# Softmax attention of one sequence per core: strips 31 and 30 of the scores kept on chip, transposed by TensorE; column maxima folded a chunk later; first loads on another queue; order of the last second layers

## The edit

Strips 31 and 30 of the scores are written by ScalarE straight into `eB[0]` and `eB[1]` (16 further slots of the ring), still stored to scratch, but not loaded back as rows. Strip 30 is transposed by TensorE inside the first strip's matmuls (`P_PACK_IN`), and `ptrans(1)` goes. The column maxima are folded one step later, through two PSUM banks in turns, the last two folds inside the first strip. The loads of strips 1 to 3 of the order are issued by the sync queue; the residuals of the first two by GpSimd's queue, with semaphores of their own. VectorE does the first subtractions and the first half's statistics in another order. The total of the weight's scale is taken two groups later, and the first LayerNorms are reordered. At the end the second layer of strip 29 of the order moves behind the last strip's matmuls, that of strip 30 behind the last transposes, and the last output is stored in halves.

```diff
-SLOT += [(8, 9, 10, 11, 0, 1, 2, 3)[i % 8] for i in range(N_SC - N_EARLY)]
+SLOT += [12 + cc for cc in range(NCH)] + [20 + cc for cc in range(NCH)]
+SLOT += [(8, 9, 10, 11, 0, 1, 2, 3)[i % 8] for i in range(2 * NCH)]
...
 P_PACK_AT = {(28, 3): 0, (28, 4): 1, (28, 5): 2, (28, 6): 3}
+P_PACK_IN = {(0, 20): 4, (0, 26): 5, (1, 0): 6, (1, 6): 7}
...
+TOTAL_AT = score_groups(4)[2]
...
+        ering += [eB[k][:, i * 512:(i + 1) * 512]
+                  for k in range(2) for i in range(NCH)]
...
+        def load(eng, t):                 # moved out of scalar_program; t = 0 is gone
...
+            if t >= 2:
+                eng.dma_start(eB[k][:, 0:n],
+                              es_d[I * P:(I + 1) * P, 0:n]).then_inc(
+                                  d_row[k], 16)
+            if t >= 1:
+                eng.dma_start(
+                    eB[k][:, n:S].rearrange("p (j x) -> p j x", x=P),
+                    es_d[(I + 1) * P:S, I * P:(I + 1) * P].rearrange(
+                        "(j p) x -> p j x", p=P)).then_inc(d_col[k], 16)
...
         def gpsimd_program(eng):
...
+            eng.wait_ge(p_er, SIDX[(28, 6)] + 1)
+            for t in range(2):
+                I = ORD[t]
+                eng.dma_start(xres[t][:, :],
+                              x_d[I * P:(I + 1) * P, :]).then_inc(d_rs0[t], 16)
...
         def vector_program(eng):
...
-                if g == (29, 0):
+                if g == (28, 1):
                     fold(1, 30, 31)
                     spread_negm(1)
-                if I == 28 and cc >= 1:
-                    fold(cc + 1, 4 * cc - 4, 4 * cc)
-                if g == (28, 5):
-                    sub(1)
+                if I == 28 and cc >= 2:
+                    fold(cc, 4 * cc - 8, 4 * cc - 4)
+            fold(8, 24, 28)
             fold(9, 28, 30)
             spread_negm(2)
...
-            for t in range(NST):
-                if t >= 1:
-                    out1_half(t - 1, 1)
-                    ln2_moments(t - 1)
-                if 1 <= t < NST - 2:
-                    sub(t + 2)
...
-                if t == 0:
-                    sub(2)
...
+            rl(0)
+            copy_row(1)
+            sub(1)
+            spread_negm(3)
+            copy_row(2)
+            out1_half(0, 0)
+            ln2_stats(0, 0)
+            sub(2)
+            for t in range(1, NST):
+                out1_half(t - 1, 1)
+                ln2_stats(t - 1, 1)
+                if t + 2 < NST:
+                    copy_row(t + 2)
+                    sub(t + 2)
+                ln2_apply(t - 1)
+                rl(t)
+                out1_half(t, 0)
+                ln2_stats(t, 0)
...
         def scalar_program(eng):
...
             def exp_row(t):
...
-                eng.wait_ge(d_row[t % 3], row_no(t))
+                if t < 2:
+                    eng.wait_ge(a_er, SIDX[(I, 7)] + 1)
+                    eng.wait_ge(v_diag, DIAG_NO[(I, 7)])
+                else:
+                    eng.wait_ge(d_row[t % 3], row_no(t))
...
-                        if g == (30, 2):
-                            load(0)
-                        if g == (28, 0):
-                            load(1)
                         if g == (28, 1):
                             exp_row(0)
-                        if g == (28, 3):
-                            load(2)
                         if g == (28, 5):
                             exp_row(1)
-                            load(3)
-                        if g == (28, 6):
-                            exp_col(1)
+            exp_col(1)
+            for k in range(4, 8):
+                p_pack_out(k)
...
         def tensor_program(eng):
...
-                    eng.wait_ge(v_fold, k - 1)
+                    eng.wait_ge(v_fold, k - 2)
                 eng.wait_ge(v_cm, CM_NO[last])
+                bk = bank[6 + k % 2]
...
-                    if g == SCALE_AT:
+                    if g == TOTAL_AT:
                         eng.wait_ge(v_tot, 2)
...
-                        if g == (29, 0):
+                        if g == (28, 1):
                             fold(1, 30, 31, (30, 7))
-                        if g[0] == 28 and g[1] >= 1:
-                            fold(g[1] + 1, 4 * g[1] - 4, 4 * g[1],
-                                 (28, g[1] - 1))
-                        if g == (28, 2):
-                            negm_rows(1)
-            fold(9, 28, 30, (29, 7))
+                        if g[0] == 28 and g[1] >= 2:
+                            k = g[1]
+                            fold(k, 4 * k - 8, 4 * k - 4, (28, k - 2))
...
+                        if t == 0:
+                            if (nb, pos) == (0, 2):
+                                fold(8, 24, 28, (28, 6))
+                            if (nb, pos) == (0, 6):
+                                fold(9, 28, 30, (29, 7))
+                            if (nb, pos) == (0, 16):
+                                negm_rows(1)
+                            if (nb, pos) == (1, 4):
+                                negm_rows(2)
...
+                        if t == 0 and (nb, pos) in P_PACK_IN:
+                            p_pack(P_PACK_IN[nb, pos])
...
-                    if nb == 0 and t >= 2:
+                    if nb == 0 and 2 <= t < LAST:
                         second(t - 2)
+            second(LAST - 2)
+            pack("o", 31)
             second(LAST - 1)
-            pack("o", 31)
             second(LAST)
...
         def sync_program(eng):
...
-            ptrans(1)
-            res_load(0)
+            for t in range(1, 4):
+                load(eng, t)
...
-            out_store(LAST)
+            for nb in range(2):
+                eng.wait_ge(v_fin, half_no(LAST, nb))
+                eng.dma_start(
+                    out_d[I * P:(I + 1) * P, nb * 512:(nb + 1) * 512],
+                    outb[LAST % 2][:, nb * 512:(nb + 1) * 512]).then_inc(
+                        d_last[nb], 16)
```

More of the change, by code:

```diff
@@ L245, in build_nc @@
         d_b = sem("d_b")
-        d_er = [sem(f"d_er{i}") for i in range(12)]
+        d_er = [sem(f"d_er{i}") for i in range(28)]
         d_lt = [sem(f"d_lt{i}") for i in range(3)]
@@ L254, in build_nc @@
         d_res = [sem(f"d_res{i}") for i in range(2)]
+        d_rs0 = [sem(f"d_rs0{i}") for i in range(2)]
         d_out = [sem(f"d_out{i}") for i in range(2)]
+        d_last = [sem(f"d_last{i}") for i in range(2)]
         d_pt = [sem(f"d_pt{i}") for i in range(2)]
@@ L310, in row_no @@
         def row_no(t):
-            return 16 * (t // 3 + 1)
+            return 16 * (t // 3 + (1 if t % 3 == 2 else 0))
         def col_no(t):
@@ L319, in pt_no @@
         def pt_no(t):
-            return two_no(t) - (0 if t % 2 else 16)
+            return 16 * (t // 2)
         def er_dst(g):
             return ering[SLOT[SIDX[g]]][:, 0:width(*g)]
+        def load(eng, t):
+            I = ORD[t]
+            k = t % 3
+            n = (I + 1) * P
+            if t >= 3:
+                eng.wait_ge(a_row, t - 2)
+                if t >= 4:
+                    eng.wait_ge(a_col, t - 3)
+            upto = N_SC - 1
+            if t == 1:
+                upto = SIDX[(31, 7)]
+            elif t == 2:
+                eng.wait_ge(p_er, SIDX[(28, 3)] + 1)
+                upto = SIDX[(28, 0)]
+            elif t == 3:
+                upto = SIDX[(28, 0)]
+            if t <= 4:
+                for i in newest(upto):
+                    eng.wait_ge(d_er[SLOT[i]], er_no(i))
+            if t == 1:
+                eng.wait_ge(v_ap, NST)
+                for s in range(29, 32):
+                    eng.wait_ge(d_lt[s % 3], lt_no(s))
+            if t >= 2:
[7 more added lines that the diff above has]
+                        "(j p) x -> p j x", p=P)).then_inc(d_col[k], 16)
         def gpsimd_program(eng):
@@ L483, in fold @@
                 eng.reduce_max(rm3[:, a:b, 8],
-                               MC[:, 0:(b - a) * P].rearrange(
+                               bank[6 + k % 2][:, 0:(b - a) * P].rearrange(
                                    "p (i x) -> p i x", x=P),
@@ L497, in spread_negm, with copy_row @@
                                   ALU.add).then_inc(v_tmp, 1)
+            def copy_row(t):
+                eng.wait_ge(p_mr, t)
+                eng.tensor_copy(mrow[:, :], MB[:, 0:P]).then_inc(v_mc, 1)
             def sub(t):
@@ L503, in sub @@
                     "p (j x) -> p j x", x=P)
-                eng.wait_ge(p_mr, t)
-                eng.tensor_copy(mrow[:, :], MB[:, 0:P]).then_inc(v_mc, 1)
                 eng.wait_ge(v_mc, t)
@@ L556, in vector_program @@
             ln_apply(5)
+            ln_stats(6)
+            ln_stats(7)
             s0 = score_groups(0)
@@ L559, in vector_program @@
             score(s0[1])
-            ln_stats(6)
-            ln_stats(7)
-            score(s0[2])
             ln_apply(6)
             ln_apply(7)
+            score(s0[2])
             score(s0[3])
@@ L615, in out1_half @@
```

(113 more changed lines are left out.)

5 lines of the change are left out of this document (2 added, 3 removed).

## The program it belongs to

```python
def ln(x):  return (x - mean(x)) / sqrt(var(x) + 1e-5)          # over the last axis

f = einsum('bsd,hd->bsh', ln(x), W) + b                          # project
e = einsum('bih,bjh->bij', f, f) + clip(|i - j|, 0, 10) * 0.01   # symmetric scores
x = x + einsum('bij,bjh->bih', softmax(e), f)                    # f is key and value too
scale = max(mean(|wf|), 1e-5);  q = clip(round(wf / scale), -1, 1)
x = x + einsum('bsi,oi->bso', ln(x), q * scale)
```

## Where the time went without the edit

| | |
|---|---|
| time before, median of 3 | 983.23 us (982.23 to 992.05) |
| profiled execution, its own time | 986.48 us |
| span of its slowest core (core 3) | 984.9 us |
| spans of the other seven cores | 959.7 to 967.0 us |
| PE busy on core 3 | 934.4 us (95%) |
| DVE busy on core 3 | 569.8 us (58%) |
| ACT busy on core 3 | 313.7 us (32%) |
| POOL busy on core 3 | 281.7 us (29%) |
| core 3, 400 to 440 us: PE busy, granted clock | 20.34 us of 40, 0.74 |
| core 4, 400 to 440 us: PE busy, granted clock | 33.85 us of 40, 0.91 |

### Its profile

How to read it: one execution, slowest core, us unless ns; L and a number is a source line. 1 busy time by engine, 2 the same in 40 slices (tenths; PEclk the granted TensorE clock), 3 DMA queues, 4 the chain that set the end, 5 groups by cost and what they waited for, 6 DMA issues and landing times.

```text
span 984.9 us, 15162 instructions; the slowest of 8 cores (959.7 to 984.9 us)
## 1 busy us (share of the span) xinstructions
PE 934.4 (95%) x4668; PEld 452.7 (46%) x4668; DVE 569.8 (58%) x909; ACT 313.7 (32%) x481; POOL 281.7 (29%) x304
## 2 busy tenths in 40 slices
PE   7989998999999998379999999999999999999997
PEld 6754443444444444134444444444444444444443
DVE  6676675979784675083455355454655546455432
ACT  4645553343433443032222231321322223132200
POOL 5111120313131221043303323442533424344210
PEclk9999999999999998789999999999999999999999
DMA  9589997989977489986999899999998988988331
GB/s 275 180 226 213 257 265 212 272 230 249 192 208 151 141 289 266 124 238 177 243 215 229 227 220 213 235 234 223 223 236 210 237 224 226 230 211 192 102 82 64
DMA packets 250270, 207.83 MB, mean 211 GB/s; under 512 B 157648, under 2 KB 221520, under 8 KB 247888
## 3 DMA queue, kind: packets, MB, share of 16 engines
q1 hardware_dynamic: 170848, 105.15, 49.0%
q10 hardware_dynamic: 68592, 67.11, 26.2%
q0 software_dynamic: 10752, 34.61, 10.9%
HBM read 115.35 MB, written 53.48 MB: 171 GB/s over the span
## 4 chain that ended last, share of the span: by engine, by line
PE 85%; DMA 5%; DVE 3%; SPq 2%; issue 2%; ACT 1%; POOL 1%; DVEq 0%; ACTq 0%; POOLq 0%
PE pb L1120 42%; PE pb L966 21%; PE pb L1034 11%; PE pb L949 10%; DMA xres<-x 3%; SPq L1194 2%; DMA ln1T<-lnb 1%; DMA xb<-x 1%; POOL acc L370 1%; DVE st L403 1%; DVE st L404 0%; POOL acc L383 0%; DVE eB L509 0%; DVE lnb L422 0%; PE pb L927 0%
## 5 line engine op out<-in xcount | busy, mean ns | idle before, releaser
L1120 PE MATMUL pb<-f,pTb 128*128 128x512 bf16 x1024 | 231.8, 382 | 16.1 <-DMA pTb<-p 16.1
L966 PE MATMUL pb<-fT 128*128 128x512 bf16 (+3 forms) x1152 | 233.8, 363 | 1.0 <-ACT fT L725 1.0
L1120 PE MATMUL pb<-f,pTa 128*128 128x512 bf16 x1024 | 232.1, 383 | 0.0
L618 DVE SCALAR_TENSOR_TENSOR o<-pb,st,xres 128x512 f32<-128x512 f32 x64 | 48.1, 751 | 229.5 <-PE pb L1120 191.7
L966 PEld LDWEIGHTS pb<-fT 128*128 128x128 bf16 x1152 | 110.3, 98 | 117.7 <-issue 3.8
L1120 PEld LDWEIGHTS pb<-f,pTb 128*128 128x128 bf16 x1024 | 101.0, 100 | 135.4 <-issue 20.0
L349 POOL DMA_DIRECT2D escr<-er x144 | 78.0, 542 | 280.3 <-ACT er L743 196.5
L1120 PEld LDWEIGHTS pb<-f,pTa 128*128 128x128 bf16 x1024 | 101.2, 100 | 119.5 <-issue 4.4
L463 DVE TENSOR_REDUCE rm<-er 128x1 f32<-128x512 f32 (+2 forms) x144 | 92.0, 640 | 66.1 <-ACT er L743 61.3
L743 ACT COPY er<-pb 128x512 f32<-128x512 f32 (+2 forms) x144 | 78.1, 550 | 135.4 <-PE pb L966 108.8
L1034 PE MATMUL pb<-wqT,ln2T 128*128 128x512 bf16 x512 | 117.4, 383 | 1.4 <-ACT ln2T L703 1.4
(11 more groups left out here) (84 smaller groups left out, 501.2 us busy)
## 6 DMA issues: line engine op xcount, KB each, us to landing
escr<-er POOLq DMA_DIRECT2D x120, 256.0 KB, 6.1
xres<-x SPq DMA_DIRECT2D x32, 512.0 KB, 6.6
out<-outb SPq DMA_DIRECT2D x32, 512.0 KB, 5.6
xb<-x SPq DMA_DIRECT2D x27, 512.0 KB, 6.2
fst<-ft SPq DMA_DIRECT2D x16, 512.0 KB, 7.3
wst<-wt SPq DMA_DIRECT2D x8, 512.0 KB, 12.6
eB<-escr ACTq DMA_DIRECT2D x2, 1984.0 KB, 13.4
eB<-escr ACTq DMA_DIRECT2D x2, 1920.0 KB, 24.3
```

Of the source, the lines that this page charges most:

```text
L966: inst = eng.matmul(bk[:, 0:n].rearrange("p (a x) -> p a x", x=P), fT4[:, I, h, :], fT4[:, 4 * cc:4 * cc + n // P, h, :], start=(h == 0), ...
L1120: inst = eng.matmul(bank[2 * (t % 2) + nb][:, :], pT[t % 2][:, j * P:(j + 1) * P], f_sb[:, j * D + nb * 512:j * D + (nb + 1) * 512], start ...
```

## Forecast, written ahead of the run

TensorE, busy 95% of the slowest core's span, was taken as the bound: 983.2 - 16.1 - 5.3 - 2.8 + 2.4 - 2 = 959.4 us. With another 2 to 4 us of small waits freed, 957 us was predicted, range 947 to 971.

## Measured

Run time went down by 3.7%.

The kernel after takes 944.47 us (median of 4, lowest 943.84), the kernel before on the same chip 982.73 us. The ratio is 0.9631, 95% interval 0.9568 to 0.9693: clearly faster, by 38 us where 26 were forecast, and outside the forecast range.

What follows compares the result with a forecast made beforehand.

Steps and rivals of the forecast that it cites:

- main cause: Slowest core, second strip: TensorE waits for the transposing DMA of strip 30's row part; the 16.1 us go entirely.
- the scale's total: TensorE's wait for the total of the weight's scale, asked for two groups later: 2.8 us gone on every core.
- the folds: Folds waiting for VectorE's previous fold, given two banks and a step more of slack: 5.3 us gone on every core.
- the third strip: Residuals come earlier and VectorE no longer stands behind them: another 2 to 4 us of small waits freed there.
- the end: A second layer fills the wait for the last LayerNorm and the last 16 matmuls follow directly: 2 us saved, estimated.
- the new transposes: TensorE's 31 added transposes of strip 30, at 0.55 us for seven: a cost of about 2.4 us.
- a gain of 7.7 us plus 2 to 4: Typical core: loses 5.3, 2.8 and 2 against 2.4, from 967.6 to about 960 us; third-strip waits free 2 to 4 more.
- The second strip: The slowest core's 16.1 us wait there for strip 30's transposing DMA, expected to go entirely.
- the core with the slow DMA: The slowest core, 19 us behind a typical one, its DMA taken as full at the second strip, where it waits 16.1 us.
- The rival: Loads sharing the transposes' queue move the 16 us stall one strip on: 994 us; slower by over 1% given 0.04.

## Looking back

### Why the prediction was wrong

Direction and main cause were right, the size was not: 957 us (947 to 971) was forecast, 944.47 measured.

**The main cause.** The transposing DMA of strip 30's row part, in the busiest stretch of the DMA, held TensorE at the second strip. Taken off the DMA alone in the kernel before, with TensorE doing the 31 transposes, it brings 964.63 us, a ratio of 0.9795 (0.9716 to 0.9874), which is about 20 of the 38 us. The other half, 18 to 20 us, is small waits of TensorE: at the start, the scale's total, the folds, the third strip and the end, with the matmuls that ran at a lower granted clock behind some of them. With the transposing DMA put back alone into the kernel after, the whole gain is gone: 980.66 us where it stands first on its queue (ratio to before 0.9992), 992.21 us behind two loads (1.0046). There the waits for it were 13.7 to 36.5 and 10.7 to 51.2 us on all eight cores, longer than the 16.1 us on one core before. I had forecast that the wait goes entirely, and it does.

**The step that failed: the sum took the named waits at their own length and put the rest of the small ones at almost nothing.** It was 983.2 - 16.1 (the wait for the transpose) - 5.3 (the folds) - 2.8 (the scale's total) + 2.4 (the new transposes) - 2 (the end), and it has no term for the matmuls behind a wait. On core 3 PE's busy time fell by 10.6 us (934.4 to 923.8) and its idle time by 33.9. The page before showed the first: a granted clock of 0.74 and 0.91 on two cores from 400 to 440 us. A core without the stall shows it as plainly: for it the forecast was a gain of 7.7 us plus 2 to 4, and core 4 went from 966.0 to 940.1, by 25.9 us. What each term measured:

- The second strip, 16.1 us by the waits row: 21.9 us on core 3, nothing on core 4. 16.07 is the wait, 2.08 the next one for VectorE, and the rest matmuls at the lower clock (58 in 14.67 instead of 12.68 us, 5 in 2.29).
- The new transposes, 2.4 us: 1.7 us from their starts to those of the next matmuls.
- The scale's total, 2.8 us: put back alone it costs 4.7 us. Two cores with the same wait of 2.84 us, one at clock 1.00 behind it and one at 0.91, took 30.41 and 32.09 us for the same 152 matmuls.
- The folds, 5.3 us of waits: put back alone they cost 6.0 us by the medians, for 5.2 us of waits against the 1.6 that were left in the kernel after, so about 3.6 us of waits cost about 6.
- The end, 2 us by estimate: 4.4 us. The order of the second layers is 1.5 of them (old order put back alone, 30.9 us from the last strip's start against 29.3). The last 16 matmuls at full clock are 1.7 (5.30 to 3.61 us), the statistics by halves 0.6, and about 0.6 is left for the output stored in halves, which was not tried alone.
- The start was left out of the sum: 3.3 us on core 3, 5.2 on core 4. Before, six cores waited 1.3 to 6.2 us for the DMA of a normalized input of a projection (`ln1T`), after the change none does. That the reordered first LayerNorms did it is likely and not shown; they were not tried alone.
- The third strip, "2 to 4 us of small waits": 5.0 us on core 3, 6.5 on core 4. With only strip 30's transpose moved, the waits for the maxima's row at this place go on every core, since VectorE no longer stands behind a residual load (34.0 us on core 3 before).

Most of what went is idle time, and much of it had slow matmuls behind it. The Trainium skill, TensorE: Matmul & The Clock Gate, Part 1, states that a gate in front of the array sets its clock, 1.2 or 2.4 GHz, by how busy the engine has been. The traces agree: 0.50 in one whole window of 20 us in a stall, 1.00 from 440 to 900 us in the kernel after, where PE is never idle, and matmuls of 0.63 us against 0.38 us.

**What was wrong about the stalled core.** I wrote of "the core with the slow DMA". No one core has it. In fifteen other executions of the same kernel before, for which the spans are on record, the slowest core is 0, 1, 2, 3, 4 or 6, at 973 to 988 us, and often two or three cores lag together. This fits a transpose that has on each core a chance to land late, with a metric that takes the worst of eight; no trace of those executions was kept, so it isn't shown. It would also account for the range of the kernel before, 975 to 989 us in these executions, against 943.8 to 944.9 for the kernel after.

**The rival** was a stall that moves on to the next strip, at 994 us. It did not come: the next big transpose, of 30 blocks, landed in 10.7 and 10.3 us on the two cores looked at. But with the transpose behind the loads on one queue the kernel took 992.21 us, so the hazard that it named is real.

**What stays open.** Why the DMA falls to less than half of its throughput. In flight beside the transpose were the column loads of the next strips (512-byte pieces), a row load and the quantized weights; which of them does it, if any, was not tried. The later large transposes, one at a time beside one strip's loads, land in 10 to 12 us. Nor does any run tell why the transpose issued 12 us earlier landed late on all eight cores (33 to 57 us, waits of 13.7 to 36.5), where in the profiled execution before it was late on one (39.0 us, against 14.9 to 20.3 on the others).

### What to carry to other kernels

Count a wait of TensorE at its length plus what the granted clock shows behind it: here 2.8 us cost 4.7, and 3.6 cost about 6. Sum a core without the big stall as carefully as the slowest one, since it sets the time once the stall is gone: here it gained 25.9 us where 10 to 12 were forecast. A wait that stands on one core in the profile may be a draw that every core makes; look at the spans of several executions before calling one core slow, and count it in full when the metric is the slowest core. Before a latency-critical transpose is given to a transposing DMA, look at what else is in flight there: 31 transposes on a 95% busy TensorE cost 1.7 us, and the DMA a wait of 16.1 us on one core before and of 10.7 to 51.2 us on all eight with it put back.

### What the runs showed of the hardware

- A transposing DMA of 31 blocks of 128x128 bf16 took 56.8 us to land on one core while the DMA share was 1.28 and 1.08 and the throughput 97 and 114 GB/s; two loads of 1.9 MB beside it took 41.5 and 44.5 us. Later in the kernel after, that of 30 blocks lands in 10.7 us on core 2, and those of 29 down to 17 blocks in 10.3 and 11.2 us (medians on two cores); those of 3 to 16 blocks take 4.0 us. The Trainium skill, Advanced Engine Details and Errata, X-Bar Transpose (TRN2), says that "TRN2 transpose DMAs are as fast as regular DMAs". In the calm stretches nothing here speaks against it; in the busy one the measurement decides: there the transpose was slow, and so were the loads beside it.
- The issuing queue is held for much of the time that the transpose is under way, though not for all of it: SyncE's DMA_TRANSPOSE took 14.78 of the 39.0 us to landing in the kernel before on core 3 (12.8 to 14.4 us on the other cores, where it landed in 14.9 to 20.3), and 63.13 of 70.9 us in the worst case of the experiments. Later in the kernel after, the large transposes hold it for 4.1 to 6.1 us and the small ones for about 1.2 us or a little more. Whatever stands behind it on the queue starts that much later, as the residual load before did.
- The same idle time lowers the clock on some cores and not on others: behind 2.84 us, six cores of one execution had 0.91 over the next 20 us and two had 1.00. At the end, with the old order of the second layers put back alone, PE stood 0.6 us less than in the kernel before (0.89 and 1.41 us against 1.49 and 1.41), and the last 16 matmuls took 3.61 us and not 5.30.
